# Second layer's router in two halves, and two tiles of the first layer's results added by VectorE

### What does this kernel compute?

```
x = x + tanh(g_xattn[0]) * quantised_expert(layernorm(x))
x = x + tanh(g_ffn[0])   * ffn0(layernorm(x))   # 8 experts of 176, top 2 by softmax, and a shared one of 352
x = x + tanh(g_xattn[1]) * attention(layernorm(x), ctx)
x = x + tanh(g_ffn[1])   * ffn1(layernorm(x))   # 32 experts of 128, top 4, and a shared one of 128

ffn1: scores = sqrt(softplus(x @ router_w.T))
      idx    = top 4 of (scores + expert_bias)
      p      = scores[idx] / sum(scores[idx])
      out    = sum_e p_e * (silu(clip(x wg_e)) * clip(x wu_e)) wd_e + the shared expert
```

### What does the change do?

- The first layer's tiles 0 and 1 leave `sum_results`: VectorE adds the shared expert's sum from PSUM and four result rows itself.
- The second layer's router works in halves of four tiles, its logits in banks 4 and 5. The table of logarithm and exponential is loaded earlier, and ScalarE's layer norm is written out.
- In the second layer ScalarE, not VectorE, multiplies by `place_in_tile`.
- The first packed tile of each layer is copied from PSUM straight into `xT` (`stage_first`).
- The last `keep_busy(5)` becomes `keep_busy(3)`; the fillers of the last layer norm write bank 6.

```diff
-BY_PE = [[(t, j) for t in range(NT) for j in range(2)],
+BY_PE = [[(t, j) for t in range(TPB, NT) for j in range(2)],
...
+            def stage_first(F):
+                act.wait_ge(t_xT_psum[F.f], 1)
+                nc.scalar.copy(xT[:, 0, :, :].rearrange("p c s -> p (c s)"), bank[0][:, 0:D]).then_inc(t_xT[F.f], 1)
...
                 if not started:
+                    stage_first(F)
                     for i in range(EARLY):
                         keep_tile(F, i)
...
-                    if (2 if started else 0) <= s < F.pairs:
+                    if (2 if started else 1) <= s < F.pairs:
...
                 if i == 6:
+                    stage_first(F0)
                     keep_tile(F0, 0)
                     act.wait_ge(pairs_known, 2)
                     tiles0 = load_tiles(mybir.EngineType.Activation, F0, 0)
-                    stage_tile(F0, 0, tiles0)
...
-            normalise_and_turn(3)
-
+            normalise(3, 0)
             nc.scalar.preload_act_table_set("natural_log_exp_and_others")
...
+            normalise(3, 1)
+            keep_lnT(3, 0)
+            normalise(3, 2)
+            keep_lnT(3, 1)
+            normalise(3, 3)
+            keep_lnT(3, 2)
...
+            logits_abs(0)
+            keep_lnT(3, 3)
+            logits_exp(0)
+            sum_ln(0)
+            logits_abs(1)
+            logits_exp(1)
+            softplus_ln(0)
+            sum_ln(1)
+            root_of_ln(0)
+            softplus_ln(1)
+            root_of_ln(1)
             nc.scalar.preload_act_table(ACT.Silu)
+            act.wait_ge(one_ready, 2)
+            n1 = F1.packed * F1.chosen * NT
+            nc.scalar.activation(at_tile_flat[:, 0:n1], at_one_flat[:, 0:n1], ACT.Copy, scale=place_in_tile).then_inc(placed, 1)
             pairs(F1)
...
-                nc.vector.tensor_scalar(both[:, 0], ones, place_in_tile, None, ALU.mult)
+                if not F.f:
+                    nc.vector.tensor_scalar(both[:, 0], ones, place_in_tile, None, ALU.mult)
...
             def add_results(b):
-                dve.wait_ge(sums_psum[0], TPB * (b + 1))
+                if b == 0:
+                    dve.wait_ge(t_y_psum[0], F0.pairs + TPB)
+                    for t in range(TPB):
+                        last_added[t] = tick(nc.vector.scalar_tensor_tensor(xr[:, t, :], sum_of(0, t), gate[:, 2:3], xr[:, t, :],
+                                                                            ALU.mult, ALU.add))
+                    for j in range(F0.chosen):
+                        for t in range(TPB):
+                            dve.wait_ge(in_yk[0][t], 16)
+                            dve.wait_ge(dve_chain, last_added[t])
+                            ins = nc.vector.scalar_tensor_tensor(xr[:, t, :], yk[0][:, t, j, :], prob_g[:, j, t:t + 1],
+                                                                 xr[:, t, :], ALU.mult, ALU.add)
...
+                    return
+                dve.wait_ge(sums_psum[0], TPB * b)
...
+            exp_sum(0)
+            softplus(0)
+            exp_sum(1)
+            softplus(1)
+            scores(0)
+            first_found = find_top(F1, biased, range(HALF))
+            scores(1)
+            found = find_top(F1, biased, range(HALF, NT))
+            dve.wait_ge(dve_chain, found)
+            choose(F1)
...
+                if F.f and g == 0:
+                    pe.wait_ge(placed, 1)
                 pe.wait_ge(at_ready[F.f], g + 1)
...
-                for t in range(NT):
+                for t in range(0 if f else TPB, NT):
                     pe.wait_ge(in_yk[f][t], 16)
...
             spread_pairs(F1)
-            keep_busy(5)
+            keep_busy(3)
```

More of the change, by code:

```diff
@@ L33 @@
 WARM_TILES = 10
+HALF = NT // 2
 FIRST_HALF, SECOND_HALF = slice(0, B // 2), slice(B // 2, B)
@@ L108, in program @@
         hT_bank, row_bank = bank[6], bank[7]
-        logits_bank = [row_bank, bank[4]]
+        logits_bank = [[row_bank, row_bank], [bank[4], bank[5]]]
         spans_bank = [bank[7 - f][:, 3 * P:3 * P + 3] for f in range(2)]
@@ L332, in program @@
         r_in = sem("r_in")
+        one_ready = sem("one_ready")
+        placed = sem("placed")
         r_abs = sem("r_abs")
@@ new lines, in tiles_of, with logits_abs, logits_exp @@
+            def tiles_of(h):
+                return slice(HALF * h, HALF * h + HALF)
+            def logits_abs(h):
+                act.wait_ge(logits, h + 2)
+                lg = logits_bank[1][h][:, 0:HALF * F1.n].rearrange("p (t e) -> p t e", t=HALF)
+                nc.scalar.activation(rt[:, 0, tiles_of(h), :], lg, ACT.Abs).then_inc(r_abs, 1)
+            def logits_exp(h):
+                act.wait_ge(r_abs, h + 1)
+                nc.scalar.activation(rt[:, 1, tiles_of(h), :], rt[:, 0, tiles_of(h), :], ACT.Exp, scale=-1.0).then_inc(r_exp, 1)
@@ new lines, in sum_ln, with softplus_ln, root_of_ln @@
+            def sum_ln(h):
+                act.wait_ge(r_sum, h + 1)
+                nc.scalar.activation(rt[:, 3, tiles_of(h), :], rt[:, 2, tiles_of(h), :], ACT.Ln).then_inc(r_ln, 1)
+            def softplus_ln(h):
+                act.wait_ge(softplus_ready, h + 1)
+                nc.scalar.activation(rt[:, 3, tiles_of(h), :], rt[:, 0, tiles_of(h), :], ACT.Ln, bias=tiny[:]).then_inc(root_ln, 1)
+            def root_of_ln(h):
+                act.wait_ge(root_ln, h + 1)
+                nc.scalar.activation(rt[:, 5, tiles_of(h), :], rt[:, 3, tiles_of(h), :], ACT.Exp, scale=-0.5).then_inc(root_exp, 1)
@@ L1034, in _, with find_top, choose @@
             layer_norm(1, last_addition)
-            def choose(F, values):
-                e, k = F.n, F.chosen
-                for t in range(NT):
+            def find_top(F, values, tiles):
+                e = F.n
+                for t in tiles:
                     ins = nc.vector.max(top[:, t, :], values[:, t, 0:e])
                 link(ins)
-                for t in range(NT):
+                for t in tiles:
                     ins = nc.vector.max_index(topi[:, t, :], top[:, t, :], values[:, t, 0:e])
-                link(ins)
+                return tick(ins)
+            def choose(F):
+                e, k = F.n, F.chosen
                 link(nc.vector.tensor_copy(topb[:, 0:k, :], topi[:, :, 0:k].rearrange("p t k -> p k t")))
@@ L1092, in at_tiles @@
                 both = at_tile_flat[:, 0:2 * m * n].rearrange("p (v m i) -> p v m i", v=2, m=m)
-                link(nc.vector.tensor_tensor(one, upto_b[:, 0:m, :].unsqueeze(2).to_broadcast([P, m, k, NT]),
-                                             tile_b[:, 0:k, :].unsqueeze(1).to_broadcast([P, m, k, NT]), ALU.is_equal))
+                nc.vector.tensor_tensor(one, upto_b[:, 0:m, :].unsqueeze(2).to_broadcast([P, m, k, NT]),
+                                        tile_b[:, 0:k, :].unsqueeze(1).to_broadcast([P, m, k, NT]),
+                                        ALU.is_equal).then_inc(one_ready, 1)
+                dve.wait_ge(one_ready, F.f + 1)
                 ones = at_one_flat[:, 0:m * n].rearrange("p (m i) -> p m i", m=m)
-                nc.vector.tensor_scalar(both[:, 0], ones, place_in_tile, None, ALU.mult)
+                if not F.f:
+                    nc.vector.tensor_scalar(both[:, 0], ones, place_in_tile, None, ALU.mult)
                 nc.vector.tensor_tensor(both[:, 1], ones, choice_b[:, 0:n].unsqueeze(1).to_broadcast([P, m, n]), ALU.mult)
@@ L1261, in add_sums @@
             def add_sums(F, t, g):
-                dve.wait_ge(sums_psum[F.f], t + 1)
+                dve.wait_ge(sums_psum[F.f], t + 1 if F.f else t + 1 - TPB)
                 after(dve, dve_chain, last_added.get(t, 0))
@@ L1268, in add_results @@
             def add_results(b):
-                dve.wait_ge(sums_psum[0], TPB * (b + 1))
+                if b == 0:
[9 more added lines that the diff above has]
+                                                                 xr[:, t, :], ALU.mult, ALU.add)
+                            if j == 0:
+                                last_added[t] = tick(ins)
+                            else:
+                                ins.then_inc(x_done, 1)
+                    return
+                dve.wait_ge(sums_psum[0], TPB * b)
+                last_added.clear()
                 for t in range(TPB * b, TPB * b + TPB):
@@ L1284, in _ @@
             e = F0.n
-            lg = logits_bank[0][:, 0:NT * e].rearrange("p (t e) -> p t e", t=NT)
+            lg = row_bank[:, 0:NT * e].rearrange("p (t e) -> p t e", t=NT)
             link(nc.vector.tensor_reduce(rsum[:], lg, AX_X, ALU.max))
@@ L1293, in _ @@
                                          rrec[:].unsqueeze(2).to_broadcast([P, NT, e]), ALU.mult))
-            choose(F0, score)
+            dve.wait_ge(dve_chain, find_top(F0, score, range(NT)))
+            choose(F0)
             front_hidden(F0, 1)
@@ L1328, in _ @@
             layer_norm(3, add_attended)
[L1331 to L1348, removed]
@@ L1349, in _, with half_tiles, exp_sum @@
```

(39 more changed lines are left out.)

### Where does the old version spend its time?

One profiled execution on the slowest core, in us unless ns is written; L12 is line 12 of the kernel. 1 busy time (PEld: TensorE's weight loads), 2 busy tenths in 40 slices (PEclk: granted clock), 3 DMA queues, 4 the chain that ended last, 5 costly groups with the idle time before them and its releaser, 6 DMA issues.

```text
span 347.3 us, 6113 instructions
## 1 busy us (share of the span) xinstructions
PE 306.0 (88%) x1592; PEld 243.6 (70%) x1592; DVE 229.8 (66%) x786; ACT 180.9 (52%) x538; POOL 120.5 (35%) x136
## 2 busy tenths in 40 slices
PE   1994767899989999999989259999999999999996
PEld 1783655598857777788767225588888787878874
DVE  4899988847362333342586486368888878768756
ACT  3768837672236454556166600267667567765310
POOL 1114233600444333443122002656553046665500
PEclk9998756999999999999999756599999999999999
DMA  8793000389322211113994000323222012222297
GB/s 245 241 411 157 0 0 3 96 385 362 96 62 62 60 32 61 62 59 115 414 430 150 30 0 15 93 78 87 80 76 63 0 59 81 93 92 77 92 335 270
DMA packets 15312, 44.51 MB, mean 128 GB/s; under 512 B 3120, under 2 KB 9520, under 8 KB 14640
## 3 DMA queue, kind: packets, MB, share of 16 engines
q1 hardware_dynamic: 9200, 30.67, 23.2%
q0 software_dynamic: 4608, 12.59, 11.4%
q10 hardware_dynamic: 1472, 0.87, 1.0%
HBM read 34.68 MB, written 9.44 MB: 127 GB/s over the span
## 4 chain that ended last, share of the span: by engine, by line
PE 72%; DVE 12%; DMA 5%; issue 3%; ACT 3%; POOL 2%; SPq 1%; DVEq 0%; ACTq 0%; POOLq 0%
PE bank L1369 56%; PE bank L1366 12%; DMA space<-results 3%; PE bank L1698 2%; DMA space<-in_ctxt 2%; PE bank L1614 2%; PE bank L1685 1%; POOL xr L522 1%; DVE space L894 1%; DVE amq L848 1%; SPq L436 1%; DVE space L932 1%; DMA results<-space,result_i 1%; ACT ln L553 1%; DVE qsc L905 1%
## 5 line engine op out<-in xcount | busy, mean ns | idle before, releaser
L1369 PE MATMUL bank<-space 128*128 (+4 forms) x650 | 160.0, 387 | 2.7 <-DVE space L925 1.4
L1369 PEld LDWEIGHTS bank<-space 128*128 128x128 f32 (+1 forms) x650 | 110.5, 186 | 27.4 <-issue 3.8
L483 POOL DMA_INDIRECT space<-ln_rows,token_i x48 | 45.7, 952 | 83.6 <-PE bank L1366 34.2
L1224 DVE SCALAR_TENSOR_TENSOR space<-space,keep,bank 128x256 f32 x86 | 41.3, 480 | 40.0 <-PE bank L1369 24.2
L1366 PE MATMUL bank<-cst,space 128*128 128x128 f32 (+1 forms) x285 | 54.4, 287 | 12.9 <-DMA space<-in_ctxt 7.3
L490 POOL DMA_INDIRECT results<-space,result_i x48 | 46.7, 973 | 54.7 <-DVE space L1224 54.4
L1366 PEld LDWEIGHTS bank<-cst,space 128*128 128x128 f32 (+1 forms) x285 | 38.6, 148 | 25.5 <-issue 11.8
L695 ACT ACTIVATE space<-space 128x128 f32<-128x128 f32 x71 | 22.1, 311 | 41.8 <-DVE space L1244 41.8
L1244 DVE TENSOR_SCALAR space<-bank 128x256 f32<-128x256 f32 x71 | 30.2, 426 | 15.4 <-PE bank L1369 12.8
L653 ACT COPY space<-space 128x256 f32 x86 | 35.5, 413 | 1.3 <-ACT space L647 0.8
L701 ACT COPY space<-bank 128x128 f32<-128x128 f32 (+1 forms) x86 | 24.7, 288 | 18.6 <-PE bank L1366 18.0
(11 more groups left out here) (199 smaller groups left out, 389.5 us busy)
## 6 DMA issues: line engine op xcount, KB each, us to landing
space<-in_w SPq DMA_DIRECT2D x1, 6528.0 KB, 19.8
space<-in_w SPq DMA_DIRECT2D x1, 6144.0 KB, 19.2
space<-results SPq DMA_DIRECT2D x8, 512.0 KB, 7.6
space<-in_gu SPq DMA_DIRECT2D x1, 3520.0 KB, 11.6
ln_rows<-ln SPq DMA_DIRECT2D x8, 256.0 KB, 10.6
space<-results SPq DMA_DIRECT2D x8, 256.0 KB, 5.1
space<-in_dn0a SPq DMA_DIRECT2D x1, 1408.0 KB, 15.5
xr<-in_x SPq DMA_DIRECT2D x4, 256.0 KB, 6.2
```

The source lines that it names most:

```text
L483: nc.gpsimd.indirect_dma_start(xg[:, j % RING, :], None, ln_rows[f], bass.IndirectOffsetOnAxis(ap=token_i[:, j:j + 1], axis=0)).then_inc(i ...
L1224: nc.vector.scalar_tensor_tensor(out_tile, out_tile, keep[:, s:s + 1], bank[6 + s % 2][:, 0:D], ALU.mult, ALU.add).then_inc(t_y[f], 1)
L1369: return nc.tensor.matmul(dst, lhsT, rhs, start=start, stop=stop)
```

### What were the times without the change?

| | |
|---|---|
| Time, median of 3 runs | 349.69 us (348.36 to 349.85) |
| Profiled execution, its own time | 349.18 us |
| Its span in the profile | 347.3 us |
| PE busy | 306.0 us, 88% |
| DVE busy | 229.8 us, 66% |
| ACT busy | 180.9 us, 52% |
| POOL busy | 120.5 us, 35% |
| Mean granted TensorE clock | 0.931 |

### Did it help?

The edit saved 0.77% of the run time.

The changed kernel took 346.81 us (median of 6, 344.22 to 348.00) beside 349.77 us (median of 6, 348.31 to 350.18) of the kernel before: 3.0 us less, a ratio of 0.9923 with a 95% interval of 0.9897 to 0.9949. Run again in the last experiment, it took 345.39 us beside 348.70: 0.9906 (0.9882 to 0.9930). Both times the execution whose trace is kept was the fastest of its series, 344.22 and 343.83 us; that of the kernel before took 349.18 us. A ratio is taken over the fast runs of both kernels in the same rounds (one of the ten runs with the router whole, at 350.66 us, was slow and is left out of it) and differs by up to 0.002 from the quotient of the medians.

The account below looks back on a forecast made before the run. Bound: a chain of short steps waiting for one another between the layers' pairs. Gains 1.6 + 1.2 + 0.4 + 0.9 + 0.4 = 4.5, less 0.5 for clock: 4.0 off 349.7, 345.7 us (342.5 to 348.2).

Parts of the forecast that it names:

- Tiles 0 and 1 of the first layer added by VectorE: End of first layer: six VectorE additions replace waiting for TensorE's sums; statistics start 1.6 us earlier, kept by following tiles.
- The router in halves: Second layer's router: first half's exponential and logarithm run before the last logits; searches end at 199.8, not 201.0: 1.2 gained.
- The multiplication by `place_in_tile` moved to ScalarE: Before the first at_places: 0.49 leaves VectorE, ScalarE's copy ends just ahead; 0.4 gained, capped by ten filler matmuls.
- Two filler matmuls less: Before the second layer's pairs: two of five TensorE fillers go, 0.46 us each, 0.9 gained.
- The first packed tile copied directly into `xT`: Before the second layer's first product: direct copy replaces waiting for PSUM copies, table and staging copy; 0.4 us gained.
- The clock: Second layer's first pairs: less filler and an earlier start put more pairs at TensorE's lower clock; 0.5 us lost.

Follow-up runs that it names:

- the last experiment: The changed kernel unaltered, timed again beside the kernel before with only VectorE's additions for tiles 0 and 1: 345.39 us (0.9906) and 348.39 us (0.9982).

### Why the kernel became faster, and by less than predicted

The prediction was 345.7 us, 4.0 less than before; the kernel took 346.81, 3.0 less than the 349.77 beside it, and 345.39, 3.3 less, when it was run again. The direction and the range (342.5 to 348.2) held. That the second series lies only 0.3 us from the forecast is partly luck: in the traces one term was 0.8 us too large, the clock's was wrong in sign by 1.7 us, and the whole came to 4.7 us, of which the medians show only 3.0 and 3.3.

The main cause is in the second layer: from the last copy into `lnT` through the router to the first product, the trace shows 27.57 us instead of 30.23 (8.58 + 8.17 + 8.78 + 2.04 against 9.79 + 8.49 + 9.63 + 2.32), 2.66 less. The largest piece, 1.21 us, is the cutting of the router into two halves of four tiles. With the router alone put back in one piece the kernel took 347.37 us, 0.9965 of before (0.9935 to 0.9995), where the changed kernel is at 0.9923 (0.9897 to 0.9949) and 0.9906 (0.9882 to 0.9930): the first of these intervals overlaps that of the whole router, the second just misses it. Three kernels with the halves took 345.43, 345.54 and 345.83 us in the same rounds as the whole router's 347.37, and in the traces the router's interval, from the last copy into `lnT` to the cast behind the searches, went back from 8.58 to 9.79 us. The other pieces were not undone one by one; the kernel with the whole router, which has them all, is still faster than before, and how they divide is read from the traces alone. The first layer's part adds little that can be measured: alone it gave 0.9982 (0.9957 to 1.0007), and without it the changed kernel was still at 0.9913.

Point by point:

- Tiles 0 and 1 of the first layer added by VectorE, forecast at 1.6 us, "kept by the following tiles, since VectorE's chain paces them". This step failed. The two tiles themselves were ready 1.9 us earlier (the statistics began 2.65 us after the last hidden product instead of 4.53), more than forecast. But the third and fourth tile became the next in line, and TensorE waited 1.16 us for their result rows to be read back from DRAM; only 0.82 us reached the second normalisation (9.46 instead of 10.28), 1.01 in a second trace. The first normalisation, of tiles 0 and 1 themselves, gained no more (7.27 us after the last hidden product instead of 8.08), as VectorE's program puts its last steps behind the additions of tiles 2 and 3. In four traces of other kernels with this part, the same interval was 8.56, 8.74, 9.43 and 10.45 us, that is, from 1.7 us gained to 0.2 lost, with TensorE waiting 0.19 to 2.14 us for those rows (the 9.43 is of a kernel whose sums of tiles 2 and 3 needed no result rows; there TensorE waited 1.57 us for tile 4's). Before, TensorE summed tiles 0 and 1 first and then went on to tile 2 without a wait. The stretch of the pairs, far behind, was about 0.5 us longer in the traces with this part than in those of the same kernels without it (102.09 against 101.52, 102.86 against 102.39); whether that is chance is open.
- The router in halves, 1.2 us: 1.21 (8.58 instead of 9.79), the same in five traces with the halves, and back to 9.79 with them undone. At most 0.14 of it is the earlier table load, as the absolute value of the last logits began 1.76 instead of 1.90 us after the last copy into `lnT`. From there to VectorE's first score product, the exchange between ScalarE and VectorE took 1.78 us instead of 3.75, as the first half's share of it runs before the last logits come and each instruction is shorter. VectorE's scores and searches behind it took 5.04 us instead of 4.14, as the halved instructions are not half as long: 0.29 us instead of 0.42 for a multiplication. The Trainium skill, VectorE: DVE Perf Modes, in the section on the TRN2 errata, gives (N + 151)/0.96 ns for a VectorE addition of two float32 tensors of N elements; an estimate by that is 0.29 us at 128 elements and 0.42 at 256. The trace agrees: the router's addition of the expert bias took 0.29 and 0.43 us.
- The multiplication by `place_in_tile` moved to ScalarE, 0.4 us: 0.32. ScalarE took 1.15 us for what VectorE did in 0.49, but ended at 206.00, before VectorE's first table of places did at about 206.15. The ten filler matmuls, which were forecast to cap this gain, did not: TensorE waited 1.05 us behind them, 0.37 before.
- Two filler matmuls less, 0.9 us: 0.85 (9.63 less 8.78, from the first matmul of places to the first gathered tile's transposition).
- The first packed tile copied directly into `xT`, 0.4 us: 0.28 (2.32 less 2.04, from there to the first product).
- The clock, 0.5 us against it. This went the other way in the traces: the full level came back near 217.7, 0.6 us behind the start of the first product, and not 4.5 us behind it as before. First to second product took 1.38 instead of 2.29 us and the pairs after it 0.3 less, 1.2 us gained. Most of the 0.91 goes with the clock: in the trace whose level stayed low until 218.9, with the first product at 216.40, the same step took 2.13 us. The 0.3 is less than the differences between traces of kernels with the same pairs (101.52 to 102.15). In five more traces of kernels with three fillers it came back between 217.8 and 219.8, also with the router whole; with all five fillers and the whole router, as before or with the tiles' part alone, at 226.0 and 224.8. Which part moves it was not isolated. Filling TensorE's 9 us of idle time behind the router with 36 matmuls on zeros kept 1.00 until 208, but the level fell then, and the time was 345.43 us, no different from the changed kernel's.

The parts sum to 4.7 us in the trace (161.49 against 156.81), more than the 3.0 and 3.3 us of the medians. Both traces of the changed kernel are of the fastest execution of their series (344.22 and 343.83 us), so they show it at its best. No trace is of a slower execution of the changed kernel, so what those lose, and where, is not shown. One trace is of a kernel's median execution: the one whose sums of tiles 2 and 3 needed no result rows, at 345.54 us. From the last hidden product to the last sum of a pair it took 156.75 us, no more than the changed kernel's 156.81 and 156.70, but its last hidden product began at 165.33 us instead of 163.77 and 163.84, though the instructions up to there are the same. So some 1.5 us arose ahead of the stretch compared, with the same code. Late result rows and the clock may add to the spread: of 42 executions of the kernel before, the 23 with a mean granted clock of 0.931 had a median of 349.3 us and the 14 with 0.941 one of 348.4, and five of the first six changed ones had 0.931 to 0.936, the fastest 0.950. Against the clock stands the changed kernel's second trace, whose mean was 0.940 and whose stretch was no longer (156.70 us), and its second series, in which executions of the same mean, 0.940, took 343.83 and 346.05 us. That split stays open.

### What carries over to other kernels?

When a faster engine takes the first item of a pipeline, look up what the second item waits for: it is now needed earlier by all that the first one saved, and a load that had been hidden may end last. A step that runs on all tiles at once and waits for the last of them can be cut in two even where an instruction on half the elements takes more than half the time, if the first half fits into that wait. Where a part's price is below the spread of the runs, the interval between two fixed operations in the trace tells more than the medians, but a late load must be looked for in several traces, because one shows only one landing.

### What did the runs show of the hardware?

- Eight loads of 256 KB, issued one after the other by SyncE 0.47 us apart: the third landed 4.71 us after its issue began in the changed kernel, 4.52 in its second trace, 5.68 in that with the tiles' part alone and 4.00 in that with TensorE's gap behind the router filled (the chain of waits); with the router whole TensorE started on its rows 3.9 us after its issue began (166.44 less 162.57). The Trainium skill, DMA: Bandwidth & Descriptors, in its anatomy of one DMA on GpSimd's path, fits a DMA with about 2.0 us plus its bytes at 436 GB/s; an estimate by that for three such loads at once is 2.0 + 3 x 0.6 = 3.8 us. These loads are SyncE's, so it is a yardstick only: the two shortest are 0.1 and 0.2 us above it, the others 0.7 to 1.9 us, and the measurement decides.
- The granted clock fell from 2.4 to 1.2 GHz at 208 to 209 us with TensorE busy from 205.6 on, after 7.9 us of fillers, the mask's matmuls, an idle stretch of 2.15 us and the matmuls of places. That was in the kernel with its gap filled. Without the 36 fillers the clock was at the lower level from about 194 to 204, rose, and was down again by 208 in the changed kernel's second trace and near 211 in its first. That it would fall with TensorE at work was not expected.
